# Whole-number operands for the products of a 16-bit-quantised feed-forward, rows of a sparse expert layer added onto h in DRAM, and a last expert's second product in another loop order

### What is the reference?

```python
def L0_ffn(x):                       # 2 of 8 experts for each token, no capacity limit
    top_w, top_i = top_k(x @ router_w + router_b, 2); top_w = softmax(top_w)
    # tokens sorted by expert; each row: (silu(x @ gate[e]) * (x @ up[e])) @ down[e] * its weight
    return zeros_like(x).at[sorted_token_idx].add(ff_out)     # two rows are added for each token

def L1_ffn(x):                       # 4-bit weights in blocks of 32, 16-bit activations
    def act_qdq(x):                  # one scale for the whole tensor
        scale = max(max(abs(x)) / 32767, 1e-12)
        return clip(round(x / scale), -32768, 32767) * scale
    x = act_qdq(x)
    up   = act_qdq(x @ lpbq_dequant(w_up).T)        # 256 -> 768
    gate = act_qdq(x @ lpbq_dequant(w_gate).T)      # 256 -> 768
    sig  = fixed_qdq_u16(sigmoid(gate))
    gate = act_qdq(gate * sig)
    return act_qdq(gate * up) @ lpbq_dequant(w_down).T        # 768 -> 256

def L3_ffn(x):                       # 8 experts with 384 slots each, 2 experts for each token
    h = gelu(xb[e] @ w1[e]); y = h @ w2[e]          # 256 -> 1024 -> 256
    return out.at[src].add(weight * y) + bias

h = h + L0_ffn(layernorm(h)); ...; h = h + L1_ffn(layernorm(h)); ...; h = h + L3_ffn(layernorm(h))
```

### Which lines change?

In `quantised` the rounded x is kept as whole numbers in f32r, and each weight as two f32r parts (a high part by ScalarE, the rest by VectorE); each f32 matmul becomes two f32r matmuls, and the scale is applied when ScalarE copies the product out. Only 3 of the 9 turns of weights come before the products; the other 6 lie between pairs. x is cut into whole numbers chunk by chunk of 384 tokens. PSUM banks are freed by ScalarE's copy, no longer by VectorE's maximum. The scaling back of `up` moves from the gate pairs to the sigmoid loop. The second product has the same form, with its whole-number rows in two buffers.

In the sparse layer SyncE first writes `h` into the first half of `made` and zeros into the second, the scatters add, and SyncE reads `made` back at the end of the same block into the place of the expert weights; the boundary then needs one addition where it had two.

In the last stage the eighth expert's second product runs one tile of 128 rows after the other.

```diff
 # boundary
                 dve.wait_ge(core.made_in[i // 4].sem, 32)
-                nc.vector.tensor_tensor(made[:, 0, i:i + 4, :], made[:, 0, i:i + 4, :], made[:, 1, i:i + 4, :], ALU.add)
-                dve.drain()
-                nc.vector.tensor_tensor(h[:, i:i + 4, :], h[:, i:i + 4, :], made[:, 0, i:i + 4, :], ALU.add)
+                nc.vector.tensor_tensor(h[:, i:i + 4, :], made[:, 0, i:i + 4, :], made[:, 1, i:i + 4, :], ALU.add)
...
-                if made is not None:
-                    for r in range(4):
-                        sp.wait_ge(core.rows_sent[r].sem, 16 * len(range(r, TILES, 4)))
 # sparse_experts
+            sp.wait_ge(S.zeros_ready.sem, S.zeros_ready.value(0, 1))
+            whole = [made[k * TOKENS:(k + 1) * TOKENS, :].rearrange("(i s) d -> s i d", s=SEQ) for k in range(2)]
+            sp.dma_start(whole[0], S.h[:, :, :]).then_inc(S.rows_ready.sem, 16)
+            sp.dma_start(whole[1], nothing[:, :].unsqueeze(1).broadcast_to([SEQ, IMAGES, D])).then_inc(S.rows_ready.sem, 16)
             for out, src, landed in later:
                 sp.dma_start(out, src).then_inc(landed.sem, 16)
+            for r in range(RING):
+                sp.wait_ge(S.rows_sent[r].sem, 16 * len(range(r, TILES, RING)))
+            for i in range(0, IMAGES, 4):
+                for k in range(2):
+                    sp.dma_start(S.rows_back[:, k, i:i + 4, :], whole[k][:, i:i + 4, :]).then_inc(S.made_in[i // 4].sem, 16)
...
-                                        oob_is_err=False).then_inc(S.rows_sent[t % RING].sem, 16)
+                                        oob_is_err=False, compute_op=ALU.add).then_inc(S.rows_sent[t % RING].sem, 16)
...
+            pool.wait_ge(S.rows_ready.sem, S.rows_ready.value(0, 32))
             for t in range(TILES + 2):
 # capacity_experts
+            def last_down(e):
+                pe.wait_ge(S.w2_split.sem, S.w2_split.value(e, 1))
+                pe.wait_ge(S.part_made.sem, S.part_made.value(e, 0))
+                for r in range(CR):
+                    cols = slice(r * P, (r + 1) * P)
+                    for k in range(HK):
+                        if r == 0 and k % 2 == 0:
+                            pe.wait_ge(S.hid_ready.sem, S.hid_ready.value(e, k // 2 + 1))
+                        last = product(nc, ps[:, 4 + r, 0:D], (hid[:, 0, k, cols], hid[:, 1, k, cols]),
+                                       (w2[:, 0, k, :], w2[:, 1, k, :]), k == 0, k == HK - 1)
+                    last.then_inc(S.out_ready.sem, 1)
 # quantised
+    TURNS = 9
+    jobs = [("turn", n) for n in range(3)]
+    for n in range(len(PAIRS)):
+        jobs.append(("pair", n))
+        if n % 3 == 2 and 3 + n // 3 < TURNS:
+            jobs.append(("turn", 3 + n // 3))
...
+            def pair(n):
+                w, m, c = PAIRS[n]
+                claim(number["pair", n])
+                if n < CHUNKS:
+                    pe.wait_ge(x_cut.sem, x_cut.value(0, n + 1))
...
                 for k in range(DK):
-                    last = nc.tensor.matmul(ps[:, n % 8, 0:CT], wT[:, w, k, m * P:(m + 1) * P],
-                                            S.xT[:, k, c * CT:(c + 1) * CT], start=k == 0, stop=k == DK - 1)
+                    for v in range(2):
+                        last = nc.tensor.matmul(bank(("pair", n))[:, 0:CT], w_parts[:, v, w, k, m * P:(m + 1) * P], xq[:, k, c * CT:(c + 1) * CT],
+                                                start=k == v == 0, stop=k == DK - 1 and v == 1)
...
                     for m in range(DK):
-                        last = nc.tensor.matmul(ps[:, 2 * c + m, 0:CT], downT[:, k, m * P:(m + 1) * P],
-                                                gate[:, k, c * CT:(c + 1) * CT], start=k == 0, stop=k == HK1 - 1)
+                        for v in range(2):
+                            last = nc.tensor.matmul(ps[:, 2 * c + m, 0:CT], down_parts[:, v, k, m * P:(m + 1) * P],
+                                                    xq[:, k % 2, c * CT:(c + 1) * CT], start=k == v == 0, stop=k == HK1 - 1 and v == 1)
...
+            def taken(n):
+                w, m, c = PAIRS[n]
+                act.wait_ge(S.product_ready.sem, S.product_ready.value(0, number["pair", n] + 1))
+                nc.scalar.activation(row_of(w, m)[:, c * CT:(c + 1) * CT], bank(("pair", n))[:, 0:CT],
+                                     ACT.Copy, scale=scales[:, X, 2:3]).then_inc(S.slot_free[0].sem, 1)
...
+            def lows(n):
+                dve.wait_ge(S.copied.sem, S.copied.value(0, n + 1))
+                for (q, count, out), (_, _, below) in zip(turned_parts(n, 0), turned_parts(n, 1)):
+                    cols = slice(q * P, (q + count) * P)
+                    last = nc.vector.tensor_tensor(below, like(bank(("turn", n))[:, cols], out), out.bitcast(F32), ALU.subtract)
+                last.then_inc(low_made.sem, 1)
...
+            for c in range(CHUNKS):
+                nc.vector.tensor_scalar(chunk(S.xT, c), chunk(S.xT, c), scales[:, X, 3:4], ROUND, ALU.mult, ALU.add)
+                dve.drain()
+                nc.vector.tensor_scalar(chunk(xq, c), chunk(S.xT, c), ROUND, None, ALU.subtract).then_inc(x_cut.sem, 1)
...
-                after = n - HALF_PAIRS - 6
-                if after >= 0 and after % 3 == 0 and taken < HK1:
-                    wait_rounded(UP0 + taken + 1)
-                    back(up[:, taken, :], UP)
-                    taken += 1
...
             for m in range(HK1 + 2):
                 if m < HK1:
                     wait_rounded(GATE0 + m + 1)
...
+                    wait_rounded(UP0 + m + 1)
+                    back(up[:, m, :], UP)
...
+                if m >= 2:
+                    dve.wait_ge(row_used.sem, row_used.value(0, m - 1))
+                nc.vector.tensor_scalar(xq[:, m % 2, :], gate[m], ROUND, None, ALU.subtract).then_inc(S.moved.sem, 1)
```

More of the change, by code:

```diff
@@ L1368, in place_attention @@
     S = core
+    S.far = ctx.enter_context(nc.sbuf_tensor("far", [8, 5 * P], BF16))
     W = 2 * IMAGES
@@ L2237, in sparse_experts @@
     raw = S.expert
+    nothing = sb("nothing0", [SEQ, D])
     rpad = sb("router_pad", [P, DK, 32])
+    S.zeros_ready.turns(0)
+    S.rows_ready.turns(0)
     small = S.xn[:, :, :].rearrange("p a d -> p (a d)").rearrange("p (n i e) -> p n i e", n=8, e=EXPERTS)
@@ L2598, in sparse_experts @@
     S.flat_copied.close(1)
+    S.zeros_ready.close(1)
+    S.rows_ready.close(32)
     S.lane_ready.close(QUARTERS + 1)
@@ L2701, in _ @@
                 hidden(e)
-                down(e, e < EXPERTS - 1)
+                if e < EXPERTS - 1:
+                    down(e, True)
+                else:
+                    last_down(e)
         @block.scalar
@@ L2841, in quantised @@
     raw = S.raw
-    downT = sb("downT", [P, HK1, D])
+    rounded = lambda name, shape: ctx.enter_context(nc.sbuf_tensor(name, shape, F32R))
+    w_parts = rounded("wide_parts", [P, 2, 2, DK, HK1 * P])
+    down_parts = rounded("down_parts", [P, 2, HK1, D])
+    xq = rounded("x_cut", [P, DK, TOKENS])
     up = sb("up", [P, HK1, TOKENS])
-    gate = sb("gate_act", [P, HK1, TOKENS])
+    gate = [raw[:, m * TOKENS:(m + 1) * TOKENS] for m in range(3)] + [S.yT[:, m, :] for m in range(DK)] + [S.late[:, 0:TOKENS]]
     tops = sb("tops", [P, 2, HK1 * CHUNKS])
@@ L2858, in quantised, with bank, row_of, turned_parts @@
     HALF_PAIRS = HK1 * CHUNKS
+    TURNS = 9
[4 more added lines that the diff above has]
+            jobs.append(("turn", 3 + n // 3))
+    number = {job: j for j, job in enumerate(jobs)}
+    low_made, x_cut, row_used = S.sig_ready, S.g_ready, S.norm_ready
+    for s in (low_made, x_cut, row_used):
+        s.turns(0)
+    def bank(job):
+        return ps[:, number[job] % 8, :]
+    def row_of(w, m):
+        return gate[m] if w else up[:, m, :]
+    def turned_parts(n, part):
+        parts, q = [], 0
+        while q < 4:
+            w, rest = divmod(4 * n + q, 2 * HK1)
+            if w < 2:
+                a, k = divmod(rest, DK)
+                out = w_parts[:, part, w].rearrange("p k (a n) -> p a k n", n=P)[:, a:a + 2]
+                count = 4
+            else:
+                a, k = divmod(rest, HK1)
+                count = min(4 - q, HK1 - k)
+                out = down_parts[:, part, k:k + count, a * P:(a + 1) * P]
+            parts.append((q, count, out))
+            q += count
+        return parts
+    def like(flat, out):
+        if len(out.shape) == 4:
+            return flat.rearrange("p (a k n) -> p a k n", a=2, k=DK)
+        return flat.rearrange("p (k n) -> p k n", n=P)
+    def chunk(t, c):
+        return t[:, :, c * CT:(c + 1) * CT]
     BUFS = 2
@@ L2867, in _, with claim, turn @@
         def _(pe):
-            for n in range(9):
-                if n >= 4:
-                    pe.wait_ge(S.copied.sem, S.copied.value(0, n - 3))
+            def claim(j):
+                if j >= 8:
+                    kind, n = jobs[j - 8]
+                    if kind == "turn":
```

(104 more changed lines are left out.)

16 lines of the change are left out of this document (8 added, 8 removed).

### Where does the old version spend its time?

One profiled execution on the slowest core, in us unless ns is written; L12 is line 12 of the kernel. 1 busy time (PEld: TensorE's weight loads), 2 busy tenths in 40 slices (PEclk: granted clock), 3 DMA queues, 4 the chain that ended last, 5 costly groups with the idle time before them and its releaser, 6 DMA issues. The chain is left out here.

```text
span 1454.3 us, 20888 instructions
## 1 busy us (share of the span) xinstructions
PE 1093.3 (75%) x7694; PEld 742.1 (51%) x7694; DVE 911.5 (63%) x1767; ACT 539.2 (37%) x954; POOL 193.2 (13%) x147
## 2 busy tenths in 40 slices
PE   6788873799187658901989999868976886359996
PEld 5445542465144335500544565648943454259996
DVE  3677666464646564777286556645466787677774
ACT  0544432233137644684234334334225430213331
POOL 0000000475010000000000111100000000026662
PEclk9799885799589968955979999968977898569999
DMA  6000009322300000000000000010000000335552
GB/s 208 1 2 1 1 2 347 110 81 68 87 1 2 2 0 1 1 0 0 17 1 1 1 1 1 1 58 24 0 1 1 2 1 2 102 123 140 148 151 49
DMA packets 21844, 63.12 MB, mean 43 GB/s; under 512 B 3816, under 2 KB 14151, under 8 KB 19024
## 3 DMA queue, kind: packets, MB, share of 16 engines
q1 hardware_dynamic: 13248, 44.35, 9.2%
q0 software_dynamic: 7584, 12.99, 3.8%
q10 hardware_dynamic: 912, 4.45, 0.9%
HBM read 51.24 MB, written 11.98 MB: 43 GB/s over the span
## 5 line engine op out<-in xcount | busy, mean ns | idle before, releaser
L2889 PE MATMUL ps<-gate_act,downT 128*128 128x384 f32 x96 | 33.0, 507 | 65.5 <-DVE gate_act L3059 65.5
L1061 PE MATMUL ps<-wide,stat 64*96 64x384 f32 x256 | 68.9, 620 | 12.6 <-ACT wide L1287 10.0
L358 PE MATMUL ps<-con,xn 96*128 96x96 f32 x192 | 32.6, 370 | 57.3 <-DVE xn L427 57.3
L2779 POOL DMA_INDIRECT yT<-rows,row_source x24 | 42.0, 1748 | 247.2 <-DVEq L1984 199.1
L2710 ACT ACTIVATE gelu_out<-ps 128x768 f32<-128x768 f32 x32 | 26.1, 815 | 129.8 <-PE ps L273 118.9
L278 ACT ACT_TABLE_LOAD x32 | 41.1, 1283 | 84.0 <-PEq L998 56.4
L2881 PE MATMUL ps<-xT,yT 128*128 128x384 f32 x192 | 63.6, 495 | 4.8 <-DVE xT L2984 4.8
L1169 DVE RECIPROCAL recip<-ps 128x96 f32<-128x96 f32 x64 | 48.1, 752 | 29.6 <-PE ps L1088 27.2
L600 PE MATMUL ps<-late_w,xT 128*96 128x512 f32 x128 | 60.3, 610 | 7.1 <-DVEq L682 7.1
L2578 POOL DMA_INDIRECT xT<-rows,source x31 | 34.5, 1113 | 224.7 <-DVEq L2533 214.0
L358 PEld LDWEIGHTS ps<-con,xn 96*128 96x128 f32 x192 | 28.1, 204 | 62.5 <-DVE xn L427 54.8
(11 more groups left out here) (416 smaller groups left out, 2932.3 us busy)
## 6 DMA issues: line engine op xcount, KB each, us to landing
w_raw<-in_moe SPq DMA_DIRECT2D x16, 1024.0 KB, 5.3
expert_raw<-in_moe SPq DMA_DIRECT2D x8, 768.0 KB, 7.5
late_w<-in_att SPq DMA_DIRECT2D x1, 3072.0 KB, 26.1
rows_back<-made SPq DMA_DIRECT2D x8, 384.0 KB, 8.4
raw_w<-in_raw SPq DMA_DIRECT2D x1, 2304.0 KB, 16.6
expert_w<-in_moe SPq DMA_DIRECT2D x1, 2048.0 KB, 7.9
patches<-in_patches ACTq DMA_DIRECT2D x2, 768.0 KB, 8.8
patches<-in_patches SPq DMA_DIRECT2D x2, 768.0 KB, 17.3
```

What stands on the lines that cost most here:

```text
L358: last = nc.tensor.transpose(forth[i % RING][:, m, :], xn[:, i % XN, m * P:(m + 1) * P], ident[0:SEQ, 0:SEQ])
L1061: last = nc.tensor.matmul(scores[u % 2][0:R, b, :, :], stat[half, c % 2, m, image(u)], wide[half, c % 2, m, :, image(u)], start=True, stop ...
L2889: last = nc.tensor.matmul(ps[:, 2 * c + m, 0:CT], downT[:, k, m * P:(m + 1) * P], gate[:, k, c * CT:(c + 1) * CT], start=k == 0, stop=k == ...
```

### How long did it take before?

| what | value |
| --- | --- |
| time before, median (lowest to highest) | 1459.57 us (1459.11 to 1460.8) |
| profiled execution, its own time | 1456.08 us |
| its span | 1454.3 us |
| mean granted TensorE clock, share of full | 0.848 |
| busy PE / VectorE / ScalarE / GpSimd | 1093.3 / 911.5 / 539.2 / 193.2 us |
| sparse layer: starts of three matmul groups of L2316, tile to tile | 341.20, 344.22, 347.24 us |
| sparse layer: one gather (L2578) and one scatter (L2584) on GpSimd, after gaps marked "issue" of 0.30 and 0.53 us | 1.03 and 1.02 us |
| sparse layer: last scatter on GpSimd starts, boundary block starts | 364.24 and 370.60 us |
| SyncE's issue of the eight reads of `made` | 370.72 us, 4.92 us long |
| quantised layer: first weight transpose, first product, start of the gate tensor's scale | 546.67, 557.25 and 623.71 us |
| quantised layer: second product starts, last ScalarE copy of it starts (0.49 us long) | 686.33 and 719.33 us |

### What was expected?

The prediction took TensorE to set the pace of both quantised products, with VectorE then leading in the gate half. Its terms, -23 +3 -15 -7 +4 -3 = -41 us, gave 1418 us, range 1402 to 1436.

### Did it help?

Run time went down by 1.7%.

The changed kernel takes 1433.87 us (median of 4 runs, 1432.1 to 1438.18) against 1460.09 us of the kernel before in the same session, 26.2 us less: a ratio of 0.9833 with a 95% interval of 0.9802 to 0.9864. The profiled execution took 1433.62 us, its span is 1430.7 us, the mean granted clock 0.834 (before: 1456.08, 1454.3 and 0.848).

What follows compares the result with a forecast made beforehand.

Steps and rivals of the forecast that it cites:

- the sigmoid loop: Quantised layer: moving the scaling back of up makes this loop VectorE's, about 3 us given back.
- First product: Quantised layer: TensorE needs some 34 us for the pairs, VectorE leads in the gate half; 23 us saved.
- Second product: Quantised layer: falls from 33.0 us to about 17, with ScalarE's copies in the tail; 15 us saved.
- Sparse layer: Sparse layer and its boundary: 7 us gained at the boundary, about 4 us lost to adding scatters, 3 us faster.
- the earlier read and the single addition: Sparse boundary: four additions of 1.2 us go and reads start inside the block's end; 7 us saved.
- the adding scatter: Sparse tile loop: costs GpSimd more, the four-deep ring hides most; about 4 us lost.
- Last expert's new loop order: Last stage: the last expert's staggered scatters save about 3 us.
- strongest way to a slower kernel: Sparse tiles each grow 1.5 us, gate half held by VectorE while the clock falls: 1465 us; slower given 0.03.

### Why was the prediction right in direction and 16 us too low?

The forecast was 1418 us with a range of 1402 to 1436; measured were 1433.87 us. Faster, and inside the range, but 2 us from its upper end: it expected 41 us and 26 came. Only one term came out clearly better than foreseen (the sigmoid loop, by 1 us), so the sum hides no misses that cancel; that the time lies in the range is owed to the range's 34 us.

**The main cause of the gain is the two f32r matmuls in the place of one f32 matmul.** With the quantised products alone the kernel took 1430.71 us against 1458.99 us before, 28.3 us less, where the whole change gives 26.2. In the traces one f32 matmul of 128x128 by 384 columns costs 0.66 to 0.69 us and one in f32r 0.173 us (16 in 2.77 us), so a pair of them costs half. TensorE had set the pace of both products, busy without a gap; it is now busy for 37.3 us in place of 63.6 in the first product and for 19.3 in place of 33.0 in the second. The run with the products alone does not take the f32r matmuls apart from the other edits to the quantised layer; starting the products with only three turns of weights in front of them shows as 2.6 us in the trace. The Trainium skill says in "FP8 and Floating Point Precision", section "TensorE Precision Notes", that true fp32 takes 4 passes through the array; the ratio of 0.66 to 0.173 here, 3.8, agrees if an f32r matmul takes one.

**First product: foreseen 23 us, came 20.9.** The forecast said that in the gate half, the second half of the pairs, VectorE takes the lead over from TensorE with 24 us of maxima. TensorE did lose the lead: it is done at 598.8, and the scale begins at 608.10. But it lost it to two engines. Between 584.5 and 604.2 ScalarE, which copies the products and rounds `up`, is busy for 19.6 of 19.7 us and VectorE for 17.4, and VectorE waits for ScalarE's copies twice, 0.96 and 1.30 us; only the last 5.8 us, from 602.3 on, are VectorE's alone, four maxima of 1.92 us and largest values of 1.74 us a row. The forecast left ScalarE out. By size it was off by little: the gate half took 24.8 us in place of 24, and the part ahead of it 31.4 in place of 30.

**Second product: foreseen 15 us, came 12.7.** The forecast priced all six rows of the second product at the full clock. The trace shows the granted clock at 0.50 for the first 5.3 us, after 74 us in which TensorE did nothing, and the first row took 5.3 us in place of 2.77, which is 2.5 us. The kernel before met the low clock too (0.50 to 0.52 for 3.7 us). The rest lies behind TensorE's last product: ScalarE's last copies and the block's end take 1.7 us. The Trainium skill, "TensorE: Matmul & The Clock Gate", section "What's actually happening", gives two states, 1.2 and 2.4 GHz; the 0.50 and 1.00 of the granted clock here are those.

**Scaling back of `up`, moved into the sigmoid loop: foreseen 3 us lost, 2.0 came** (the stretch from the gate's scale to the second product, 64.64 us in place of 62.62).

**Sparse layer: foreseen 3 us gained, and 5.6 were lost. This is the step that failed.** The change has this layer's scatters add their rows onto `h` in DRAM, after two writes that prepare the table; the outcome has three parts. The first was right: at the boundary the earlier read and the single addition gave 7.1 us (7 foreseen). The second was too small: the adding scatter was to cost 4 us because a ring of four row buffers hides GpSimd's extra time. It costs 6.8: each adding scatter takes GpSimd 1.59 us where the plain one takes 1.02, and gather, scatter and two gaps of 0.3 us make 3.25 us for each tile against TensorE's 3.02. A ring lets one engine run late for a while; it does not help against an engine that needs more time in every tile. With plain scatters and all else of the change kept (h left out of the sum) the loop took 86.93 us, as before, and the kernel 1426.34 us. The third part was not in the forecast at all: the first scatter came 5.9 us late. The two writes of 1.5 MB that the change adds stand in SyncE's queue ahead of the loads of later weights. The writes themselves had landed by about 255 us, before the first gather was issued at 259.44; but the last load landed at about 273 us in place of 261, so the first four gathers ran beside the loads and took 8.0 to 9.6 us to land in place of 2.7 to 3.9, and TensorE stood 5.0 us for the first two. That the loads do it was shown by holding back 4.25 MB of them, with the writes left in place: the first scatter then came 16.19 us after the first gather (16.13 before the change, 22.06 with it), and a later gather, issued beside the held loads, kept TensorE waiting 8.19 us, so that nothing was won (1435.45 us). The Trainium skill says in "DMA: Bandwidth & Descriptors", section "Issuing engines are not separate DMA queues", that transfers from all engines run on the same 16 DMA engines and interleave; the gathers that took 8.0 to 9.6 us to land beside SyncE's loads agree.

With the sparse part alone on the kernel before, the time was 1465.44 us, a ratio of 1.0042 (1.0015 to 1.0069): this part makes the kernel about 6 us slower.

**Last expert's new loop order, with its scatters apart in time: foreseen 3 us, came 1.9 in the trace.** The last scatter's start moved 1.8 us nearer to the expert's start. Of the rest, 0.82 us is a wait for the last hidden rows, which the old loop order had covered with the products of other rows. In the timed runs this part is too small to be seen.

**Stages that the change does not touch: 4 us lost, not foreseen, and explained only in part.** The retention layer takes 261.4 to 261.6 us in all six traces of kernels with the products or the sparse part changed, and 257.3 to 257.4 in three traces without either (two of the kernel before, one with a table moved in SBUF, which rules that move out). Its granted clock is lower in four of five stretches (0.82 for 0.85, 0.94 for 0.97, 0.96 for 1.00 and 0.72 for 0.75), and with the same instructions TensorE is busy there for 230.4 us in place of 224.8. The sparse part alone shows it as well as the products alone. What places the clock's falls there stays open. In the trace of the products alone this takes back 4.1 of the 30.9 us that the quantised layer gains. The other untouched stages vary from one execution to the next: the second attention stage took 145.24 and 148.31 us in two traces of the kernel before.

The forecast's strongest way to a slower kernel was that adding scatters cost 2.1 us or more, wait for their landing and lengthen each tile by 1.5 us. Half of it came: the adding scatters set the pace, but at 0.23 us for each tile, because a scatter took 1.59 us and GpSimd went on 0.3 us behind it, without waiting for its landing.

### What carries over to other kernels?

When an operand is a whole number that one f32r part holds exactly, two f32r products replace an f32 one at half of TensorE's time; then look for the next engines in that stage, all of them, before adding up the gain, and price the first microseconds after a long idle stretch at the lower clock. An engine that is "almost as full" as the one that sets the pace is a second bound: add the new cost for one turn of the loop to its own turn, and if the sum passes the other's, the loss comes in every turn, whatever the depth of the ring. Count where extra bytes move in time, not only how many, and what stands behind them in the queue: 3 MB of writes pushed 4.25 MB of loads beside the first small gathers, and that cost 5.9 of the 7.1 us that the shorter boundary gave.

### What did the runs show of the hardware that was not expected?

An adding indirect scatter of 128 rows of 1 KB takes GpSimd mostly 1.55 to 1.62 us (a few up to 2.18), a plain one about 1.0. Gathers of 128 rows issued beside 4.25 MB of plain loads took 8.0 to 9.6 us to land where others took about 3, and TensorE stood up to 8.19 us for one. And SyncE's queue is held 9.77 us by the issue of a 1.5 MB write with a repeated zero row as its source, where the write of `h` of the same size in front of it took 0.44 us to issue; the traces do not tell how much of the 9.77 us is the repeated source and how much a queue that is behind. The plain load after it was held as well: it took 6.15 us to issue, in place of 0.51 in the kernel before.
